# A two-layer network with rank attention and recurrences: 28 comparisons of the sort go to TensorE, two helper stages change places, a run of idle matmuls goes

### Which function is being tuned?

```python
def trend_attention(query, key, value):
    ...                                   # q, k: rows less their mean
    score = -(q2[..., :, None] + k2[..., None, :] - 2.0 * qk)
    flat = score.reshape(-1, n)           # n = 128 * 128, one row for each map
    tau = jnp.argsort(-flat, axis=-1)
    ranks = (jnp.argsort(tau, axis=-1) + 1).astype(score.dtype) / n
    weights = -jnp.log(ranks).reshape(shp)
    weight = weights / jnp.sum(weights, axis=-1, keepdims=True)
    return jnp.einsum('bdnm,bdmh->bdnh', weight, value)

def step(yt, wx_t):                       # the recurrence of each layer, 8192 steps
    yt = jax.nn.sigmoid(wx_t + yt @ Vt)   # yt: 16 x 128
    return (yt, yt)

x = x + _L0_conv_ref(_ln_c(x), ...)       # trend_attention between two linear maps
x = x + _L0_ffn_ref(_ln_t(x), ...)        # normalisation over the batch, then the recurrence
x = x + _L1_conv_ref(_ln_c(x), ...)       # 3 x 3 neighbourhood attention
x = x + _L1_ffn_ref(_ln_t(x), ...)        # the second recurrence
```

### What was edited?

In the second half (h = 1) of each stage whose distance k is 64 or more, 28 half stages of a batch, VectorE makes no mask. TensorE subtracts the upper keys from the lower ones into PSUM, by one matmul with the identity and one with its negative for each piece of at most 512, over four banks; ScalarE writes the mask from it with Relu. VectorE waits for the subtraction before it overwrites keys. The distances of the next batch move to the sort's slots (from 4, every 20), the mixing of the batch before to the replay's (from 190, every 9). TensorE's transposes of the distances become a function of their own. In the recurrences the 16 idle matmuls at the loop's first step become the usual two.

```diff
+def by_tensor(p, k, h):
+
+    return h == 1 and k >= 64
...
+def pieces_of(lo, hi, width=512):
...
-MIX_FIRST, MIX_EVERY = 6, 9
-DIST_FIRST, DIST_EVERY = 156, 21
+DIST_FIRST, DIST_EVERY = 4, 20
+MIX_FIRST, MIX_EVERY = 190, 9
...
         @block.sync
...
-                sp.wait_ge(s["sort"], at["dve"][i] - (2 if stage < final else 0))
+                if by_tensor(p, k, h):
+                    sp.wait_ge(s["mask_made"], at["made"][i])
+                else:
+                    sp.wait_ge(s["sort"], at["dve"][i] - (2 if stage < final else 0))
...
         @block.tensor
         def _(pe):
+            def beside(slot):
+                if (i := dist_pair(slot, 11)) is not None:
+                    dist.transposes(pe, i, 0)
+                if (i := dist_pair(slot, 13)) is not None:
+                    dist.products(pe, i, 0)
+                if (i := dist_pair(slot, 14)) is not None:
+                    dist.transposes(pe, i, 1)
+                if (i := dist_pair(slot, 16)) is not None:
+                    dist.products(pe, i, 1)
+
+            pe.wait_ge(s["band_closed"], 1)
+            for i, (stage, p, k, h, n) in enumerate(work):
+                if by_tensor(p, k, h):
+                    if at["dve_before"][stage, h]:
+                        pe.wait_ge(s["sort"], at["dve_before"][stage, h])
+                    if at["passed_before"][stage, h]:
+                        pe.wait_ge(s["passed"], at["passed_before"][stage, h])
+                    chunks = pieces_of(*pairs(c.keys[stage % 2], p, k, h))
+                    for m, (lo, hi, e, width) in enumerate(chunks):
+                        made = at["made"][i] - len(chunks) + m
+                        if made >= DIFF_BANKS:
+                            pe.wait_ge(s["mask_made"], made - DIFF_BANKS + 1)
+                        diff = packed(c.bank[DIFF_BANK + made % DIFF_BANKS], lo)
+                        pe.matmul(diff, c.ident[:, :], lo, start=True, stop=False)
+                        pe.matmul(diff, c.minus_ident[:, :], hi, start=False, stop=True).then_inc(s["diffed"], 1)
+                beside(i)
             if mix is not None:
+                pe.wait_ge(s["mask_made"], at["made"][-1])
...
         @block.vector
...
-                r = i % RING
-                dve.wait_ge(s["mask_stored"][r], 16 * (i // RING + 1))
-                own.did(dve.tensor_tensor(packed(c.mask[r], lo), lo, hi, ALU.is_gt))
+                if not by_tensor(p, k, h):
+                    r = i % RING
+                    dve.wait_ge(s["mask_stored"][r], 16 * (i // RING + 1))
+                    own.did(dve.tensor_tensor(packed(c.mask[r], lo), lo, hi, ALU.is_gt))
                 if stage < final:
+                    if at["made_before"][stage, h]:
+                        dve.wait_ge(s["diffed"], at["made_before"][stage, h])
                     own.did(dve.tensor_tensor(lower, lo, hi, ALU.min))
                     own.did(dve.tensor_tensor(upper, lo, hi, ALU.max))
...
         @block.scalar
...
+                    if by_tensor(p, k, h):
+                        r = i % RING
+                        act.wait_ge(s["mask_stored"][r], 16 * (i // RING + 1))
+                        chunks = pieces_of(*pairs(c.keys[0], p, k, h))
+                        for m, (lo, _, e, width) in enumerate(chunks):
+                            made = at["made"][i] - len(chunks) + m
+                            act.wait_ge(s["diffed"], made + 1)
+                            act.activation(c.mask[r][:, e:e + width], c.bank[DIFF_BANK + made % DIFF_BANKS][:, 0:width],
+                                           ACT.Relu).then_inc(s["mask_made"], 1)
+                    beside(i)
...
-WARM_UP, WARM_AGAIN = 20, 16
+WARM_UP = 20
...
-                    if k == 0 and q == 0 and not first:
-                        for _ in range(WARM_AGAIN):
-                            idle_work(512)
-                    elif k in TURN_OUT_AT and not first:
+                    if k in TURN_OUT_AT and not first:
```

More of the change, by code:

```diff
@@ L204, in _ @@
             dve.tensor_tensor(c.off_diag[:, :], c.ones[:, :], c.ident[:, :], ALU.subtract).then_inc(s_c, 1)
-            dve.wait_ge(s_c, 6)
+            dve.tensor_scalar(c.minus_ident[:, :], c.ident[:, :], -1.0, None, ALU.mult).then_inc(s_c, 1)
+            dve.wait_ge(s_c, 7)
             dve.tensor_tensor(c.rank_base[:, :], c.rank_base[:, :], c.off_diag[:, :], ALU.mult).then_inc(s_c, 1)
-            dve.wait_ge(s_c, 7)
+            dve.wait_ge(s_c, 8)
             dve.tensor_tensor(c.rank_base[:, :], c.rank_base[:, :], c.diag_rank[:, :], ALU.add).then_inc(s_c, 1)
@@ L405, in finish, with transposes @@
                                bias=c.q_norm[u][:, m:m + 1]).then_inc(s["dist_done"], 1)
-    def products(self, pe, i, u):
+    def transposes(self, pe, i, u):
         c, s = self.c, self.s
@@ L414, in products @@
             last.then_inc(s["transposed"], 1)
+    def products(self, pe, i, u):
+        c, s = self.c, self.s
+        g = self.round(i, u)
         for h in range(2):
@@ L463, in _ @@
                 for u in range(2):
+                    dist.transposes(pe, i, u)
                     dist.products(pe, i, u)
@@ L668 @@
 RING = 8
+DIFF_BANK, DIFF_BANKS = 4, 4
 def halves():
@@ L707, in left_out @@
     return [v[:, :, 0:k], v[:, :, 2 * p - k:2 * p]]
+def pieces_of(lo, hi, width=512):
+    s = list(lo.shape)[1:]
+    if len(s) == 1:
+        cuts = [(e, min(e + width, s[0])) for e in range(0, s[0], width)]
+        return [(lo[:, e:end], hi[:, e:end], e, end - e) for e, end in cuts]
+    inner = 1
+    for e in s[1:]:
+        inner *= e
+    if inner <= width:
+        rows = width // inner
+        cuts = [(r, min(r + rows, s[0])) for r in range(0, s[0], rows)]
+        return [(lo[:, r:end], hi[:, r:end], r * inner, (end - r) * inner) for r, end in cuts]
+    out = []
+    for r in range(s[0]):
+        out += [(a, b, r * inner + e, n) for a, b, e, n in pieces_of(lo[:, r], hi[:, r], width)]
+    return out
 def sort_schedule():
     work = halves()
-    s = {"dve": [], "dve_before": {}, "passed_before": {}}
+    s = {"dve": [], "passed": {}, "diffs": [], "made": [], "dve_before": {}, "passed_before": {}, "made_before": {}}
     last_stage = work[-1][0]
-    dve = passed = 0
-    dve_after, passed_after = [0, 0], [0, 0]
+    dve = passed = made = 0
+    dve_after, passed_after, made_after = [0, 0], [0, 0], [0, 0]
     for stage, (p, k) in enumerate(network()):
@@ L720, in sort_schedule @@
             s["passed_before"][stage, h] = needed(passed_after, p, h)
+            s["made_before"][stage, h] = needed(made_after, p, h)
         for h in range(2):
@@ L726, in sort_schedule, with chunks_of @@
             if w[0] == stage:
-                dve += 1 + (2 if stage < last_stage else 0)
-                dve_after[w[3]] = dve
+                p, k, h, n = w[1:]
+                dve += (0 if by_tensor(p, k, h) else 1) + (2 if stage < last_stage else 0)
+                dve_after[h] = dve
                 s["dve"].append(dve)
+                if by_tensor(p, k, h):
+                    made += chunks_of(p, k, h)
+                made_after[h] = made
+                s["made"].append(made)
     s["dve_steps"], s["last_stage"] = dve, last_stage
     return s
-MIX_FIRST, MIX_EVERY = 6, 9
-DIST_FIRST, DIST_EVERY = 156, 21
+def chunks_of(p, k, h, width=512):
+    if p == SLOTS // 2:
+        runs = p // k - 1
+        b, t = 1, 0 if k == p else (runs // 2 if h == 0 else runs - runs // 2)
+    else:
+        b, t = SLOTS // 4 // p, 0 if k == p else p // k - 1
+    if k == p:
+        e = p // 2 if p == SLOTS // 2 else p
+        return -(-e // width) * b if e > width else -(-b // (width // e))
+    if p == SLOTS // 2:
+        return t * -(-k // width) if k > width else -(-t // (width // k))
+    if t * k <= width:
+        return -(-b // (width // (t * k)))
+    return b * (t * -(-k // width) if k > width else -(-t // (width // k)))
+DIST_FIRST, DIST_EVERY = 4, 20
+MIX_FIRST, MIX_EVERY = 190, 9
 def pair_at(slot, first, every, pairs):
@@ L769, in beside @@
                         mix.ranked(sp)
+                        if dist is not None:
+                            dist.stored(sp)
+                            sp.wait_ge(s["sort"], at["dve_steps"])
+                            load_keys(sp, c)
                     for u in range(2):
@@ L775, in beside @@
                 if (i := dist_pair(slot, 0)) is not None:
-                    if i == 0 and mix is not None:
-                        mix.stored(sp)
                     for u in range(2):
@@ L802, in _ @@
                     beside(total + j - RING)
-            if mix is not None and dist is None:
+            if mix is None:
+                dist.stored(sp)
+                load_keys(sp, c)
+            else:
                 mix.stored(sp)
@@ L814, in _ @@
             pool.iota(c.places[:, :], pattern=[[1, SLOTS]], base=0, channel_multiplier=0).then_inc(s["places_set"], 1)
+            if dist is not None:
```

(17 more changed lines are left out.)

### What did one profiled run look like?

How to read it: one execution, slowest core, us unless ns; L and a number is a source line. 1 busy time by engine, 2 the same in 40 slices (tenths; PEclk the granted TensorE clock), 3 DMA queues, 4 the chain that set the end, 5 groups by cost and what they waited for, 6 DMA issues and landing times. The chain is left out here.

```text
span 35588.0 us, 346039 instructions
## 1 busy us (share of the span) xinstructions
PE 20983.0 (59%) x102224; PEld 12364.4 (35%) x102224; DVE 24800.1 (70%) x31079; ACT 11479.6 (32%) x29480; POOL 2314.2 (7%) x1687
## 2 busy tenths in 40 slices
PE   1013141221313122130899999988888888999999
PEld 0012020211202021120655555533333335565555
DVE  6999898999989899998433333389999983111111
ACT  2242424324242332413622222233333344222222
POOL 0000010100001010000300000000000002000000
PEclk6555565555556555555999999989999999999999
DMA  2242333334233332423311111111111112000000
GB/s 84 97 109 100 112 100 107 104 104 108 101 114 96 109 103 103 109 99 99 105 36 36 35 35 36 36 37 36 36 36 36 36 50 69 23 23 23 23 23 23
DMA packets 1991306, 2449.17 MB, mean 69 GB/s; under 512 B 616272, under 2 KB 1405776, under 8 KB 1990480
## 3 DMA queue, kind: packets, MB, share of 16 engines
q1 hardware_dynamic: 1987984, 2441.01, 23.1%
q10 hardware_dynamic: 2496, 0.01, 0.0%
HBM read 1309.23 MB, written 1131.44 MB: 69 GB/s over the span
## 5 line engine op out<-in xcount | busy, mean ns | idle before, releaser
L1262 PE MATMUL psum<-idle_work 128*128 128x512 bf16 (+2 forms) x26412 | 7387.9, 341 | 0.0
L1281 PE MATMUL psum<-scan_y,rnn_vt 128*128 128x16 f32 x32764 | 6492.7, 274 | 104.9 <-ACT scan_y L1317 104.9
L1281 PEld LDWEIGHTS psum<-scan_y,rnn_vt 128*128 128x128 f32 x32764 | 4992.5, 191 | 4464.8 <-ACT scan_y L1317 3935.8
L1317 ACT ACTIVATE scan_y<-psum 128x16 f32<-128x16 f32 x16384 | 2998.8, 183 | 8600.8 <-PE psum L1281 8271.8
L1188 DVE COPY scan_cols<-psum 128x512 f32<-128x512 f32 x512 | 354.1, 692 | 7380.9 <-PE psum L1238 7380.9
L413 PE MATMUL psum<-ident,q_tile 128*128 128x128 f32 x1024 | 192.8, 351 | 5803.4 <-ACT q_tile L385 5803.4
L895 DVE COPY_PREDICATED places<-mask,places 128x2048 int16<-128x2048 int16 (+11 forms) x1448 | 3081.8, 2160 | 729.0 <-ACT kept L960 639.5
L960 ACT ACTIVATE kept<-places 128x2048 int16<-128x2048 int16 (+11 forms) x1448 | 2471.3, 1714 | 3351.5 <-DVE places L898 3339.1
L564 PE MATMUL psum<-rank_tile,ident 128*128 128x512 f32 x512 | 380.8, 835 | 4532.3 <-ACT rank_tile L535 4532.3
L874 DVE TENSOR_TENSOR keys<-keys 128x2048 f32<-128x2048 f32 (+10 forms) x1432 | 3041.4, 2124 | 0.0
L898 DVE COPY_PREDICATED places<-mask,kept 128x2048 int16<-128x2048 int16 (+11 forms) x1448 | 3032.1, 2143 | 0.3
(11 more groups left out here) (187 smaller groups left out, 30705.2 us busy)
## 6 DMA issues: line engine op xcount, KB each, us to landing
swap_masks<-mask SPq DMA_DIRECT2D x304, 512.0 KB, 2.6
mask<-swap_masks SPq DMA_DIRECT2D x304, 512.0 KB, 3.3
scan_x<-x_mixed SPq DMA_DIRECT2D x512, 256.0 KB
normed_tile<-normed SPq DMA_DIRECT2D x128, 640.0 KB, 6.3
swap_masks<-mask SPq DMA_DIRECT2D x152, 448.0 KB, 2.5
mask<-swap_masks SPq DMA_DIRECT2D x152, 448.0 KB, 3.1
x_tile<-in_x_dram SPq DMA_DIRECT2D x128, 512.0 KB, 5.3
dist_band<-dist_tile SPq DMA_DIRECT2D x128, 512.0 KB, 4.6
```

Of the source, the lines that this page charges most:

```text
L1262: pe.matmul(c.bank[7][:, 0:columns], c.idle_work[:, 0:P], c.idle_work[:, 0:columns], start=True, stop=True)
L1281: pe.matmul(c.bank[u][:, columns(k)], vt, y, start=False, stop=True, skip_group_check=True).then_inc(s["pre_ready"], 1)
L1317: act.activation(c.scan_y[u][:, e], c.bank[u][:, e], ACT.Sigmoid).then_inc(s["y_ready"], 1)
```

### How fast was the old version?

| what | value |
|---|---|
| median of 3 runs | 35602.92 us |
| the profiled execution | 35590.13 us, span 35588.0 us |
| TensorE / VectorE / ScalarE busy | 59% / 70% / 32% of the span |
| granted TensorE clock, slices 1 to 19 of 40 (sort and replay) | 0.5 to 0.6 |
| granted clock, first recurrence (18600 to 23000 us) | 1.00 |
| granted clock, second recurrence (29900 to 35580 us) | 0.95 to 0.98 |

### Faster or slower?

Run time went down by 0.97%.

The changed kernel takes 35260.51 us (median of 4 runs, 35259.09 to 35264.78) against 35603.29 us for the kernel before in the same session: a ratio of 0.9903, 95% interval 0.9888 to 0.9917, 343 us less. The profiled execution spans 35257.0 us against 35588.0 us. That gain is the balance of larger gains and losses, which the two traces tell apart by parts of the program. A recurrence is measured here from the start of its first sigmoid to that of its last, a replay from its first predicated copy to the end of its last, and a sort from its first minimum to the replay.

The account below looks back on a forecast made before the run. The prediction took VectorE to bound the batches and the matmul and sigmoid chain the recurrences. It summed 35,603 - 350 - 190 + 280 = 35,343 us, put the likeliest case at 35,320 us, range 34,880 to 35,760.

Parts of the forecast that it names:

- The second recurrence: At its loop starts: TensorE, through with the idle matmuls, still waits 1.56 us for ScalarE, so nothing was counted.
- the first recurrence: At its loop starts: 16 idle matmuls hold the step up; removing them saves about 3.0 us per 63 bodies, 190 us.
- the exchange: In the replay: kept copies wait behind ScalarE's widening and value activations; 280 us net cost after the distances leave.
- the masks: In the batches' sorts: masks taken from VectorE are worth 440 us over 8 batches, of which 350 us were kept.
- the forecast's own two ranges: In the replay: mixing adds 670 to 1120 us over 112 pairs; 552 to 600 us of waiting leave with the distances.
- The strongest way to slower: In sort and replay: low clock makes masks bring nothing, mixing stalls cost 520 us net; about 35,930 us; slower 0.23.

### Why was the prediction right on the time and wrong on where it came from?

The main cause of the measured 343 us is a gain that the prediction did not count. The second recurrence became 434 us shorter, and some 240 us of that come from where ScalarE's code lies and not from less work: ScalarE's instruction loop had stood so that instructions were fetched again in each of its passes, and the longer program moved it off that start. The kernel before with one more instruction of ScalarE, and nothing else, took 35375.93 us in place of 35613.14 us. The changed kernel put back on the old start by 125 more instructions took 35738.38 us, 125 us slower than the kernel before. The place of the loop decides the sign of the change.

By terms, the outcome is: -184 us in the first recurrence, -434 us in the second, +677 us for the exchange of the helper stages (distances to the sort, mixing to the replay), -402 us for the masks; together -343 us. The forecast 35,320 us, by -350 for the masks, -190 for the first recurrence, nothing for the second and +280 for the exchange, came within 60 us because two errors of about 400 us stood against each other. That it came so near is luck.

- The masks. The forecast took 440 us off VectorE and kept 350, as a margin for TensorE on its low clock. With all masks put back on VectorE the changed kernel took 402 us more. VectorE waited 20.9 us in all for subtractions from 2400 to 17800 us; where the rest of the 38 us between 440 and 402 went is not shown. The mechanism was right and the discount a little too large. The granted clock was 0.62 over a whole sort (6552 to 7671 us of the changed kernel), but of the 2,560 records of subtractions 512 wide in the whole program 2,106 last under 0.75 us, as at the full clock, and 454 longer, most of them about 1.1 us. This timeline of TensorE is from a stage at granted clock 1.00, the high level (two records to a matmul):

```profile
7279.65 1.02 PE L908 MATMUL psum<-keys,minus_ident 128*128 128x512 f32 x2
...
7280.50 0.92 PE L907 MATMUL psum<-keys,ident 128*128 128x448 f32 x2
...
7281.26 0.92 PE L908 MATMUL psum<-keys,minus_ident 128*128 128x448 f32 x2
...
7282.01 1.02 PE L907 MATMUL psum<-keys,ident 128*128 128x512 f32 x2
```

Starts are about 0.8 us apart, so eight matmuls take less than 7 us beside a stage of VectorE of about 10 us.

- The first recurrence. The forecast of about 3.0 us for each of 63 loop bodies was right: 184 us, from 5658.5 to 5474.3 us. The kernel before has this line of ScalarE behind the 16 idle matmuls of a loop start, where the usual wait is 0.48 us; the step waits for TensorE alone:

```profile
21074.27 0.18 ACT L1317 ACTIVATE scan_y<-psum 128x16 f32<-128x16 f32 x1 [3.41 <-PE psum L1281]
```

- The second recurrence. The forecast counted nothing there, because TensorE, through with its idle matmuls, still waits for ScalarE. That was right for the removal of the idle matmuls and wrong for the change. Without them alone, ScalarE's program untouched, the second recurrence went from 5908.5 to 5947.4 us. The step that failed was to take ScalarE's wait of 5.23 us per loop start as given. It carries no releaser in the trace, but 270 instruction packets for 54 such waits stood beside it in the DMA queues, and the first recurrence, with the same ScalarE code, had neither. Here the wait belongs to the place of the code, and a change that lengthens ScalarE's program by 387 instructions moves it. Once it is gone, the 16 idle matmuls are what holds the step, and their removal gives 184 us here too: 237 to 250 us for the place (by time and by the trace), 184 us for the idle matmuls. The split depends on the order. With the idle matmuls already gone the place is worth 478 us (35738.38 against 35260.51 us), more than the whole measured gain, and their removal from the old start costs 39 us in the second recurrence.

By the queue, 2.21 MB over 54 passes are about 41 KB to a pass of a loop of 258 or 259 instructions from the one start, number 198 of its block of 256. From the five other starts that the runs have (3, 72, 73, 134 and 199, the first recurrences with 3 and 134) that queue moved at most 5 packets in a stretch as long, and ScalarE never waited without a releaser between steps.

The Trainium skill, "Runtime: NRT & Kernel Launch", section "Instruction fetch mechanics", says that the instruction memory of most engines holds two lines of 16 KiB, 256 instructions each, and that a taken branch to a target outside them forces a fetch before execution goes on.
- TensorE's clock followed that wait. The granted clock of 30200 to 35200 us was 0.96 in the kernel before, and 0.94 where ScalarE waited and the idle matmuls were gone; it was 1.00 in the changed kernel and in the kernel before with one instruction more. These are the rows of the stretch in the kernel before, in that kernel with one instruction more, and in the changed kernel on the old start (busy us of TensorE, its weight loads, VectorE, ScalarE and GpSimd, then granted clock, DMA share, GB/s):

```profile
30200.00:35200.00 5000.00, 4906.99 (x30127) 2975.43 (x30127) 900.72 (x3456) 1264.80 (x6910) 217.38 (x216) 0.96 0.09 23
...
30200.00:35200.00 5000.00, 4960.14 (x30914) 2984.53 (x31535) 942.00 (x3616) 1330.71 (x7232) 227.75 (x226) 1.00 0.09 24
...
30200.00:35200.00 5000.00, 4697.97 (x28654) 2907.61 (x29244) 896.48 (x3443) 1259.26 (x6881) 216.38 (x215) 0.94 0.09 23
```

The first step after such a wait, 0.67 us at the full clock, took 0.88 us in the last of them.

- The exchange. Its mechanism was forecast as it came: ScalarE's kept copies stand behind its widening of the mixing's loaded ranks, which waits for the loads, and behind its eight value activations of a pair. The size was off. In the replay VectorE's idle time ahead of the predicated copies rose from 91.6 to 199.6 us a batch (mean of batches 1 to 6, without a batch's first copy), where a replay with nothing beside it has 36.0 us. So the mixing put in 164 us a batch, about 1,124 us over its 7 batches, at the upper end of the forecast's 670 to 1,120 us; the distances' leaving took only 56 us a batch away, 389 us, and not 552 to 600 us. The forecast booked all waits for the kept copy as the distances' doing, although a bare replay has its share. Of these 735 us net, 677 us reached the kernel's time; the middles of the forecast's own two ranges would have given about 319 us, and it took 280. With the mixing's loads issued two slots earlier, and nothing else changed, the kernel took 34731.64 us, so about 529 of the mixing's 1,124 us are the wait for loads. The values' 60 us a batch, some 420 us, are most of the rest by the trace; no run moved them.

- The strongest way to slower was sought in the low clock and in the stalls. The stalls came at their upper end, but what alone would have turned the change into a loss is the place of ScalarE's loop.

### What carries over to other kernels?

For a wait that no engine ends and that repeats at each pass of a loop, read the instruction packets in the DMA queues beside it: if they are there, as here, its cost can hang on where the code lies, and any edit ahead of the loop can give or take it, so a change should be judged with the loop on the same start on both sides. Work moved beside another stage is priced by what the in-order engine that both share has to wait for there, and loads for it are issued so many slots ahead that this engine finds them landed. What a wait is worth when its neighbour leaves is read against a stretch without that neighbour, not from its whole total.

### What did the runs show of the hardware that was not expected?

One instruction more ahead of a loop of 258 or 259 ScalarE instructions took 237 us off the kernel; from the one bad start each of the loop's passes had 5 instruction packets, about 41 KB, and a wait of about 5.4 us (329.0 us in 61 waits). A TensorE subtraction of keys by two matmuls with the identity and its negative held VectorE up only 12 times from 2400 to 17800 us, 20.9 us in all.
